# Two top-2 expert layers: results scattered to token order, loaded plainly, and one weight copy per tile

## What was changed

Rows in the sorted buffer get two more columns: the token's place in token order and its first expert. A tile's outputs are scattered by GpSimd, by an indirect DMA, to that place (the first or the second of the token's two, by whether the tile's expert is the first one); padding rows get places behind the tokens. Each collection loads its batch's results with one plain DMA on SyncE's queue, and the gathers, their indices and the chain that worked out result rows go. The first and the other weights of an expert, with its number, are one array and one tile buffer of four: VectorE copies all of an even tile, ScalarE all of an odd one, except that GpSimd copies an odd tile's first weights in layer 0. Row buffers go from four to eight. The diff, cut to its core:

```diff
@@ RouteVector.place
+        v.tensor_copy(R.rows[:, turn, :, C], W.token[:, bass.ds(b * TT, TT)])
+        v.tensor_copy(R.rows[:, turn, :, C + 1], R.best_f[:, :, 0])
         v.tensor_copy(R.row[:, turn, :, :], R.row_f[:, :, :]).then_inc(R.row_ready, 1)
-        v.tensor_copy(R.row_all[:, bass.ds(b * TT, TT), :], R.row_f[:, :, :]).then_inc(R.place_step, 1)
+        v.tensor_reduce(R.new[:, 0:E], R.chosen[:, :, 0:E].rearrange("p t e -> p e t"), AX.X, ALU.add).then_inc(R.place_step, 1)
...
@@ gather and collect_index go; collect_load
-def gather(pool, nc, R, W, b, turn, k, buf=0, bufs=1):
-    t, j = divmod(k, TOP)
-    if k == 0:
-        pool.wait_ge(R.index_ready, b + 1)
-        pool.sem_inc(W.passed, 1)
-        if begun(b + 1 - bufs):
-            pool.wait_ge(R.got_var, b + 1 - bufs)
-            pool.sem_inc(W.passed, 1)
-    pool.indirect_dma_start(R.got[buf][:, t, j, :], None, W.sorted_out[0:R.slots * P, :],
-                            bass.IndirectOffsetOnAxis(ap=R.got_row[:, turn, t, j:j + 1], axis=0)
-                            ).then_inc(R.gathered[buf], 16)
-def collect_index(dve, nc, R, b, turn):
-    nc.vector.tensor_copy(R.got_row[:, turn, :, :], R.row_all[:, bass.ds(b * TT, TT), :]).then_inc(R.index_ready, 1)
...
+    sp.dma_start(R.got[buf][:, :, :, :], W.token_out[bass.ds(b * (TOP * T), TOP * T), :]
+                 .rearrange("(t p j) c -> p t j c", p=P, j=TOP)).then_inc(R.got_loaded[buf], 16)
...
@@ Experts.__init__
-        self.w1 = sb("w1", [P, n, F])
-        self.tail = sb("tail", [P, n, R.chunks * C + R.chunks + C])
-        self.tile_w1 = sb("tile_w1", [P, 2, F])
-        self.tile_tail = sb("tile_tail", [P, 4, R.chunks * C + R.chunks + C])
-        self.rows = sb("rows", [P, 4, C])
+        self.b1, self.b2, self.number = F + R.chunks * C, F + R.chunks * (C + 1), F + R.chunks * (C + 1) + C
+        self.weights = sb("weights", [P, n, self.number + 1])
+        self.w1, self.tail = self.weights[:, :, 0:F], self.weights[:, :, F:self.number]
+        self.tile = sb("tile", [P, 4, self.number + 1])
+        self.rows = sb("rows", [P, 8, ROW])
+        self.ids = sb("ids", [P, 4], U32)
...
@@ w1_copied
+def w1_copied(R, X, k, i4):
+    if R.layer == 0 and k % 2 == 1:
+        return X.w1_copied, i4 * 2 + k // 2 + 1
+    return copied(X, k, i4)
...
@@ experts_tensor
-            pe.wait_ge(X.w1_ready, c + 2)
+            pe.wait_ge(*w1_copied(R, X, k + 1, i4))
...
@@ experts_scalar
-            nc.scalar.activation(X.tile_tail[:, (k + 2) % 4, :], X.tail[:, bass.ds(e, 1), :]
-                                 .rearrange("p a f -> p (a f)"), ACT.Copy).then_inc(X.tail_ready[k % 2], 1)
-        if is_slot(R, s - 2):
-            act.wait_ge(X.out_ready, c - 1)
-            act.sem_inc(W.passed, 1)
-            act.dma_start(W.sorted_out[bass.ds((s - 2) * P, P), :], X.out[:, (k - 2) % 4, :]
-                          ).then_inc(X.out_written[(k - 2) % 4], 16)
+            first = R.width if R.layer == 0 else 0
+            nc.scalar.activation(X.tile[:, (k + 2) % 4, first:], X.weights[:, bass.ds(e, 1), first:]
+                                 .rearrange("p a f -> p (a f)"), ACT.Copy).then_inc(X.copied[1], 1)
...
@@ experts_vector
-                v.tensor_copy(X.tile_tail[:, (k + 2) % 4, :], X.tail[:, bass.ds(e, 1), :]
-                              .rearrange("p a f -> p (a f)")).then_inc(X.tail_ready[k % 2], 1)
+                v.tensor_copy(X.tile[:, (k + 2) % 4, :], X.weights[:, bass.ds(e, 1), :]
+                              .rearrange("p a f -> p (a f)")).then_inc(X.copied[0], 1)
         if is_slot(R, s - 1):
+            b = (k - 1) % 4
             dve.wait_ge(X.down_full, c)
             if begun(s - 4):
-                dve.wait_ge(X.out_written[(k - 1) % 4], 4 * X.before + 16 * (i4 + (k - 1) // 4))
-            v.tensor_tensor(X.out[:, (k - 1) % 4, :], W.m_ps[:, (k - 1) % 2, 0:C],
-                            X.tile_tail[:, (k - 1) % 4, R.chunks * (C + 1):], ALU.add).then_inc(X.out_ready, 1)
+                dve.wait_ge(X.out_written[b], 4 * X.before + 16 * (i4 + (k - 1) // 4))
+                dve.sem_inc(W.passed, 1)
+            v.scalar_tensor_tensor(X.ids[:, b:b + 1], X.rows[:, (k - 1) % 8, C + 1:C + 2], X.tile[:, b, X.number:],
+                                   X.rows[:, (k - 1) % 8, C:C + 1], ALU.not_equal, ALU.add)
+            v.tensor_tensor(X.out[:, b, :], W.m_ps[:, (k - 1) % 2, 0:C], X.tile[:, b, X.b2:X.number],
+                            ALU.add).then_inc(X.out_ready, 1)
...
@@ experts_gpsimd
-            e = expert_of(pool, R, s + 2)
-            if begun(c + 1):
-                pool.wait_ge(X.up_full, c + 1)
+        if is_slot(R, s + 3) and R.layer == 0 and k % 2 == 0:
+            e = expert_of(pool, R, s + 3)
+            if begun(c):
+                pool.wait_ge(X.up_full, c)
                 pool.sem_inc(W.passed, 1)
-            nc.gpsimd.tensor_copy(X.tile_w1[:, (k + 2) % 2, :], X.w1[:, bass.ds(e, 1), :]
-                                  .rearrange("p a f -> p (a f)")).then_inc(X.w1_ready, 1)
-    tile_sweep(pool, R, body, 2)
+            nc.gpsimd.tensor_copy(X.tile[:, (k + 3) % 4, 0:R.width], X.weights[:, bass.ds(e, 1), 0:R.width]
+                                  .rearrange("p a f -> p (a f)")).then_inc(X.w1_copied, 1)
+        if is_slot(R, s - 1):
+            b = (k - 1) % 4
+            pool.wait_ge(X.out_ready, c)
+            pool.sem_inc(W.passed, 1)
+            pool.indirect_dma_start(W.token_out, bass.IndirectOffsetOnAxis(ap=X.ids[:, b:b + 1], axis=0),
+                                    X.out[:, b, :], None).then_inc(X.out_written[b], 16)
+    tile_sweep(pool, R, body, 3)
+    body(R.slots, R.slots, 0)
...
@@ experts_sync
+            if begun(s - 2):
+                sp.wait_ge(X.out_ready, c - 2)
+                sp.sem_inc(W.passed, 1)
+            sp.dma_start(X.rows[:, (k + AHEAD) % 8, :], W.sorted_in[bass.ds(row, P), :]
...
@@ result_rows goes
-def result_rows(dve, nc, R, W):
-    v, E = nc.vector, R.n
-    step = R.table_start + 9
-    gap, rows = R.gap[:, 0:E], R.row_all[:, :, :].rearrange("p t j -> p (t j)")
-    v.tensor_scalar(R.gap_i[:, 1, 0:E], R.gap_i[:, 0, 0:E], 7, None, ALU.logical_shift_right).then_inc(R.table_step, 1)
...
@@ table_gpsimd
+    nc.gpsimd.memset(W.pads[:, 0:R.n, :], 0.0).then_inc(W.pads_set, 1)
+    pool.wait_ge(W.pads_set, 2 * R.layer + 1)
+    pool.sem_inc(W.passed, 1)
+    nc.gpsimd.tensor_scalar(W.pads[:, 0:R.n, C:C + 1], W.numbers[:, 0:R.n].unsqueeze(2), 2.0 * P, W.token_first[:, 1:2],
+                            ALU.mult, ALU.add).then_inc(W.pads_set, 1)
+    pool.wait_ge(W.pads_set, 2 * R.layer + 2)
     pool.wait_ge(R.pad_ready, R.layer + 1)
     for e in range(R.n):
         pool.indirect_dma_start(W.sorted_in, bass.IndirectOffsetOnAxis(ap=R.pad_row[:, e:e + 1], axis=0),
-                                W.zeros[:, :], None).then_inc(R.padded, 16)
+                                W.pads[:, e, :], None).then_inc(R.padded, 16)
...
@@ number_experts
+def number_experts(dve, nc, R, X, W):
+    dve.wait_ge(X.weights_loaded, R.weights_loads)
+    nc.vector.tensor_copy(X.weights[:, :, X.number], W.numbers[:, 0:R.n]).then_inc(W.experts_numbered, 1)
...
@@ final sweep, GpSimd
-                for copy in range(TT * TOP):
-                    if has(b + 1):
-                        gather(pool, nc, R[1], W, b + 1, (k + 1) % 2, copy, (k + 1) % 2, 2)
-                    if has(b) and copy == TT * TOP - 1:
-                        collect_rstd(pool, nc, R[1], W, b)
+                if has(b):
+                    collect_rstd(pool, nc, R[1], W, b)
```

More of the change, by code:

```diff
@@ L550, in body @@
         for slot in range(SLOTS):
-            if slot == 0 and has(n + 3) and layer == 1:
-                collect_index(dve, nc, Q, n + 3, turn)
             groups = schedule[slot] if has(n + 1) else []
@@ L698, in body @@
                 scatter(pool, nc, R, W, n - 3, cur, slot - 8)
-            if 1 <= slot <= 8 and has(n + 3) and layer == 1:
-                gather(pool, nc, Q, W, n + 3, turn, slot - 1)
             if slot == 13 and has(n + 3) and layer == 1:
@@ L754, in body @@
         if has(n - 2):
-            b, src = n - 2, R.total[:, :, :] if layer == 0 else R.rows[:, nxt, :, :]
+            b, src = n - 2, R.total[:, :, :] if layer == 0 else R.rows[:, nxt, :, 0:C]
             if layer == 1:
@@ L785, in body @@
                 sp.dma_start(A.k_stack[rows, new, half, :, :], W.stack_dram[1, :, half]).then_inc(A.stack_loaded, 16)
-    sp.dma_start(W.sorted_in[R.n * REGION:R.n * REGION + R.n * P, :].rearrange("(e p) c -> p e c", p=P),
-                 spread(W.zeros[:, :], 1, [P, R.n, C])).then_inc(R.zeroed, 16)
+    spare = W.sorted_in[R.n * REGION:R.n * REGION + R.n * P, :].rearrange("(e p) c -> p e c", p=P)
+    sp.dma_start(spare[:, :, 0:C], spread(W.zeros[:, :], 1, [P, R.n, C])).then_inc(R.zeroed, 16)
+    sp.dma_start(spare[:, :, C:ROW], W.spare[:, 0:R.n, :]).then_inc(R.zeroed, 16)
     if begun(first):
@@ L807 @@
 MAX_E = 14
```

(129 more changed lines are left out.)

35 lines of the change are left out of this document (14 added, 21 removed).

## The computation

```python
x = x + _layernorm(_L0_attn_ref(_layernorm(x), ...))
x = x + _layernorm(_L0_ffn_ref(_layernorm(x), ...))
x = x + _layernorm(_L1_attn_ref(_layernorm(x), ...))
x = x + _layernorm(_L1_ffn_ref(_layernorm(x), ...))
...
def _L1_ffn_ref(h, gate_w, w1, b1, w2, b2):
    x = h.reshape(Bb * Ss, Dd)
    probs = jax.nn.softmax(x @ gate_w.T, axis=-1)
    top2_p, top2_i = jax.lax.top_k(probs, 2)
    w = top2_p / jnp.maximum(top2_p.sum(-1, keepdims=True), 1e-10)
    hh = jax.nn.gelu(jnp.einsum('nd,edf->nef', x, w1) + b1, approximate=False)
    all_out = jnp.einsum('nef,efd->ned', hh, w2) + b2
    n = jnp.arange(x.shape[0])
    moe_out = w[:, 0:1] * all_out[n, top2_i[:, 0]] + w[:, 1:2] * all_out[n, top2_i[:, 1]]
    return jnp.clip(x + moe_out, -100.0, 100.0).reshape(Bb, Ss, Dd)
```

## Baseline

| | before |
|---|---|
| median of 3 runs | 2726.76 us (2725.78 to 2728.68) |
| the profiled execution's own time | 2734.48 us |
| its span | 2732.7 us |
| its mean granted TensorE clock | 0.904 |
| busy: PE, PEld, DVE, ACT, POOL | 75%, 49%, 63%, 52%, 41% |
| chain that ended last | PE 43%, DVE 19%, issue 13%, POOL 9%, ACT 6%, DMA 4% |
| attention and routing, layer 0 | about 17 to 1044 us |
| experts, layer 0 | about 1044 to 1302 us |
| start of layer 1, to its first maxima on TensorE | about 1302 to 1372 us |
| experts, layer 1 | about 2335 to 2531 us |
| final collection | about 2531 to 2733 us |

### Its profile

One profiled execution on the slowest core, in us unless ns is written; L12 is line 12 of the kernel. 1 busy time (PEld: TensorE's weight loads), 2 busy tenths in 40 slices (PEclk: granted clock), 3 DMA queues, 4 the chain that ended last, 5 costly groups with the idle time before them and its releaser, 6 DMA issues.

```text
span 2732.7 us, 64218 instructions
## 1 busy us (share of the span) xinstructions
PE 2058.7 (75%) x17604; PEld 1336.3 (49%) x17788; DVE 1719.0 (63%) x5052; ACT 1409.8 (52%) x3258; POOL 1128.9 (41%) x1397
## 2 busy tenths in 40 slices
PE   1899999898999947999179988888888882788000
PEld 0355455444555547999135544544455541677000
DVE  3777777777777524343478877877777754444444
ACT  0366666565666615777126655556555661566000
POOL 1112444343433354333533345445454325322776
PEclk9899999999999958999579999999999995899555
DMA  5232234222332032222334333433334303233222
GB/s 147 62 100 66 68 97 104 71 68 80 91 100 69 26 101 61 69 69 66 92 87 116 87 88 107 115 84 91 83 102 111 80 25 109 84 96 94 85 85 80
DMA packets 232254, 233.42 MB, mean 85 GB/s; under 512 B 31324, under 2 KB 211996, under 8 KB 223740
## 3 DMA queue, kind: packets, MB, share of 16 engines
q1 hardware_dynamic: 172608, 176.42, 24.3%
q0 software_dynamic: 17088, 35.03, 4.7%
q10 hardware_dynamic: 42300, 18.78, 2.4%
HBM read 127.76 MB, written 103.42 MB: 85 GB/s over the span
## 4 chain that ended last, share of the span: by engine, by line
PE 43%; DVE 19%; issue 13%; POOL 9%; ACT 6%; DMA 4%; ACTq 3%; SPq 1%; DVEq 1%; another core or an unknown queue 0%; POOLq 0%
PE o_ps L196 7%; DVE neg_max L493 6%; PE m_ps L218 5%; PE s_ps L1363 5%; PE m_ps L1373 5%; PE s_ps L180 5%; POOL last_got_sb L1213 4%; PE m_ps L213 4%; PE s_ps L178 3%; DMA k_stack<-stack_dram 3%; PE misc L238 2%; ACT probs L377 2%; ACTq L1410 1%; PE misc L297 1%; ACT x_hidden L1395 1%
## 5 line engine op out<-in xcount | busy, mean ns | idle before, releaser
L493 DVE TENSOR_REDUCE neg_max<-m_ps 128x1 f32<-128x384 f32 (+3 forms) x1408 | 861.9, 638 | 336.3 <-PE m_ps L218 283.3
L377 ACT ACTIVATE probs<-s_ps 128x1024 f32<-128x1024 f32 (+3 forms) x1024 | 693.5, 702 | 435.5 <-PE s_ps L180 411.6
L218 PE MATMUL m_ps<-k_stack,q_stack 128*128 128x128 bf16 (+3 forms) x1984 | 496.7, 307 | 0.0
L213 PE MATMUL m_ps<-causal_sb,ident_sb 128*128 128x128 bf16 (+2 forms) x1408 | 356.9, 253 | 173.1 <-DVE neg_max L493 106.8
L180 PE MATMUL s_ps<-q_stack,k_stack 128*128 128x384 bf16 (+3 forms) x1928 | 477.4, 299 | 0.0
L178 PE MATMUL s_ps<-ident_sb,causal_sb 128*128 128x128 bf16 x2048 | 412.9, 222 | 36.0 <-ACT probs L377 18.5
L196 PE MATMUL o_ps<-probs,v_aug 128*32 128x512 f32 (+3 forms) x4096 | 382.9, 446 | 0.6
L1200 POOL DMA_INDIRECT sorted_in<-route_rows,route_row x256 | 255.6, 998 | 174.3 <-DVE route_row L1043 107.0
L1395 ACT ACTIVATE x_hidden<-s_ps,x_tile_tail 128x128 f32<-128x128 f32 x828 | 243.7, 367 | 103.0 <-PE s_ps L1363 63.3
L213 PEld LDWEIGHTS m_ps<-causal_sb,ident_sb 128*128 128x128 bf16 x1408 | 138.8, 99 | 318.2 <-DVE neg_max L493 239.0
L1459 POOL COPY x_tile_w<-x_w 128x512 f32 (+1 forms) x278 | 151.1, 544 | 307.6 <-PE s_ps L1363 307.6
(11 more groups left out here) (205 smaller groups left out, 2829.0 us busy)
## 6 DMA issues: line engine op xcount, KB each, us to landing
q_stack<-stack_dram SPq DMA_DIRECT2D x64, 512.0 KB, 7.4
k_stack<-stack_dram SPq DMA_DIRECT2D x64, 512.0 KB, 9.1
stack_dram<-part SPq DMA_DIRECT2D x64, 384.0 KB
x_rows<-sorted_in SPq DMA_DIRECT2D x278, 64.0 KB, 1.8
sorted_out<-x_out ACTq DMA_DIRECT2D x278, 64.0 KB, 1.6
stack_dram<-part SPq DMA_DIRECT2D x64, 256.0 KB
stack_dram<-part SPq DMA_DIRECT2D x64, 128.0 KB
kept_dram<-route_shared SPq DMA_DIRECT2D x16, 256.0 KB, 2.3
```

The lines of the kernel that those rows point to most:

```text
L213: mm(bank[:, :, keys - P:keys], W.ident16[:, :], W.causal[:, :].unsqueeze(1).to_broadcast([P, heads, P]), start=True, stop=False, skip_gro ...
L218: last = mm(bank[:, h - h0, :], A.q_stack[:, nxt, pair, qt * P:(qt + 1) * P], A.k_stack[:, nxt, half, pair, 0:keys], start=False, stop=(h ...
L377: do(A.probs[:, g % 4, :, 0:T - kt * P], W.s_ps[:, 2 * (g % 2):2 * (g % 2) + 2, 0:T - kt * P], ACT.Exp, scale=SCALE).then_inc(A.probs_read ...
L493: v.tensor_reduce(A.neg_max[:, ph, qt, h0:h0 + heads], W.m_ps[:, g % 2, 0:heads * (qt + 1) * P].rearrange("p (h k) -> p h k", h=heads), AX ...
```

## A guess before measuring

Three stretches were taken to matter: final collection, layer 1's start and the expert stages. Savings of 92 us against expert losses of 44 and 12 gave net 36 us off; predicted 2688 us, range 2635 to 2745.

## On the chip

New time over old: 1.0149, so slower.

The changed kernel takes 2768.05 us (median of 4 runs, 2763.34 to 2770.92) beside 2726.59 us before: a ratio of 1.0149, with a 95% interval of 1.0132 to 1.0167. It is slower by 41 us, 1.5%, clear of the noise. The two profiled executions, whose spans are 2732.7 and 2769.1 us, divide into stretches; they differ by 36.4 us, less than the medians, because the profiled execution before took 2734.48 us, 8 above its median, and the one after 2770.92, 3 above. An expert stage counts here from the start of its first multiplication by first weights to the end of its last matmul.

A forecast was written before the change was run, and what follows sets the result against it.

The forecast's parts named there:

- the last line: End of the forecast: 2688 us, range 2635 to 2745, chances 0.76 faster, 0.06 same, 0.18 slower.
- layer 1's expert stage: Expert stage of layer 1: VectorE's shorter copy also ends too late and GpSimd's scatter nearly fills tile time; 12 us lost.
- savings between the stages: Start of layer 1: 16 us saved on gathers, 6 us more without VectorE's chain that made result rows.
- The final collection: Last stretch, 2531 to 2733 us: plain loads save 4.0 us on each of 16 batches, 64 us, plus some 6.
- Layer 0's expert stage: VectorE's copy of 1157 columns ends after TensorE needs it; 0.65 us lost for each of 68 pairs, 44 us.
- Layer 1's shorter copy closes the same loop: Layer 1's experts: VectorE's copy there also holds up TensorE's multiplication; part of the 12 us loss.
- nearly fill a tile's time in layer 1: Layer 1's experts: GpSimd's scatter, 1.25 us per tile by the gathers, nearly fills tile time; within the 12 us loss.
- gathers at the start of layer 1: Start of layer 1: a 4 us load replaces 10 us of gathers, next two batches counted half; 16 us saved.
- the dropped chain of row operations: Start of layer 1: without VectorE's chain that turned rows into result rows, 6 us saved.
- The forecast's strongest way to slower: Both expert stages lose 0.95 us a pair, 132 us over 139 pairs, giving 2767 us; slower had chance 0.18.

## Looking back

### Why the prediction was wrong

The forecast was 2688 us, with 36 us off in its sum (off the median before that gives 2690.8, so the last line took some 3 us more than the sum); the span grew by 36.4 us instead. Of these 72 us between forecast and outcome, 50 lie in layer 1's expert stage and 23.5 in savings between the stages that did not come. The main cause of the measured outcome is that the copies which bring a tile's first weights come too late: with every copy made two tiles earlier, the same work took 2678.06 us instead of 2768.05, of which 84 us came back in the two expert stages, and it was faster than the kernel before (2724.38 on the same chip).

**The final collection was right.** The step said that without gathers only the hop to GpSimd for the reciprocal deviation stays, 4.0 us less on each batch and some 6 us at the start, 70 us in all. It measured 67.2: a batch went from 11.9 to 7.8 us, 58.1 us over the batches, with 9.1 ahead of the first; the 512 KB load lands in 4.2 us, hidden.

**Layer 0's expert stage was right, its size in part by luck.** The step took VectorE's longer copy from where it started before, found it ending behind the multiplication that now waits for it, and charged 0.65 us for a pair of tiles, 44 us. It measured 42.8, or 0.63 for a pair. The copy itself was shorter than forecast, 0.77 us where 0.90 to 1.15 was taken, and the operation that works out the tile's destination rows ahead of its output took 0.22 us as a rule. With VectorE's copies alone made earlier the stage fell from 303.2 to 268.6 us; with ScalarE's alone it stayed at 301.4. So the copies' lateness was 34.6 us of the 42.8; the other 8 stayed in every run that cured it, and no run isolates them.

**Layer 1's expert stage is the step that failed.** It said "Layer 1's shorter copy closes the same loop" (VectorE's copy ends behind the multiplication that needs it), put GpSimd's scatter beside it and took 12 us; the stage lost 62.0. The loop on VectorE was there, but a second loop was not priced. In layer 0 GpSimd copies an odd tile's first weights; in layer 1 nobody relieves ScalarE, which copies all 643 columns of an odd tile: 0.74 us, behind the activations of the tile before, which themselves wait for TensorE. The multiplication that needs the copy cannot start before them, and TensorE stood idle 91.7 us for it, where it had stood idle 32.1 us before the same multiplications in the kernel before. The diff shows it in one expression, the column at which ScalarE's copy begins: the width in layer 0, but 0 in layer 1. The runs share the loss out: making VectorE's copies earlier gives layer 1 nothing (257.6 us), ScalarE's alone gives 25.5 us, both give 49.4; with ScalarE's alone earlier, TensorE waits for VectorE's copy next. No run isolates the remaining 12.6 us of the 62. With both copies made earlier, the trace points to SyncE: TensorE waits for loads of sorted rows. SyncE issues one every 1.46 us (median), about the 1.47 us that the stage takes for a tile (208.6 / 142), and waits for nothing that the profile names. In the kernel before it issued one every 1.31 us; the change put one more wait, for an output, ahead of each of these loads.

**The scatter was not the cost.** The step that let it nearly fill a tile's time in layer 1 was harmless: with a plain store in its place the stages stayed at 301.0 and 257.7 us. It mattered in another way. With the first weights given back to GpSimd in both layers the time was 2703.55 us, because layer 1's copy and scatter together fill GpSimd (232.1 us for the stage), while layer 0 recovers to 269.0.

**The savings between the stages did not come.** The step took 16 us for gathers at the start of layer 1 and 6 for the dropped chain of row operations. From layer 0's last expert matmul to layer 1's first the changed kernel lost 1.5 us (1032.1 beside 1030.5). Five variants of it, changed in the expert stages alone, took 1022.8 to 1026.6 us there. So executions of the same code spread over 9 us, and beside the one execution before, these five saved 4 to 8 us, not 22. The traces show why, without a run that isolates it. The first load is indeed quick (4.5 us to landing), but SyncE issues it only after the constants of the attention, whose landing it waits for. After, from the timeline (SPq is SyncE's queue):

```profile
1346.50 0.40 SPq L785 DMA_DIRECT2D sorted_in<-zeros_sb  x1
1346.95 1.27 SPq L786 DMA_DIRECT2D sorted_in<-spare_sb  x1
1348.35 3.40 SPq L791 DMA_DIRECT2D stack_dram<-in_q_rows  x1
1351.79 0.59 SPq L792 DMA_DIRECT2D stack_dram<-in_k_rows  x1
...
1359.03 0.51 SPq L1252 DMA_DIRECT2D route_shared<-token_out  x1
...
1370.03 0.69 DVE L1235 TENSOR_TENSOR x_sb<-x_sb,route_shared 128x512 f32<-128x512 f32 x1
```

The stage ended at 1342.1, so the first batch is added to x 28.6 us later; before, that was 21.9 us (1302.0 to 1323.9), gathers and all, for GpSimd's gathers did not stand behind the constants. The constants themselves landed later too, 16.4 us after the stage instead of 9.2, behind a new store for the padding rows (L786). The dropped chain had not been on the path either. It ended at 2313.3 us, while GpSimd wrote the padding rows until 2327.0; the same scatters follow after, behind a new fill of their rows. Before, then after:

```profile
2312.97 0.29 DVE L1555 TENSOR_TENSOR row_all<-row_all,route_shift 128x128 f32<-128x128 f32 x1
...
2326.03 0.96 POOL L1563 DMA_INDIRECT sorted_in<-zeros_sb,route_pad_row  x1 [0.31 <-issue]
```

```profile
2348.03 1.63 POOL L1540 MEMSET probs<- 128x1820 f32 x1
...
2350.59 1.04 POOL L1548 DMA_INDIRECT sorted_in<-probs,route_pad_row  x1 [0.40 <-POOL probs L1543]
...
2367.07 0.95 POOL L1548 DMA_INDIRECT sorted_in<-probs,route_pad_row  x1 [0.30 <-issue]
```

The forecast's strongest way to slower, both expert stages losing 0.95 us a pair with all 92 us of savings kept, gave 2767 us. That the total was met is luck: the pairs lost 0.63 us in layer 0 and 0.87 (62.0 / 71) in layer 1, 105 us instead of 132, and 68 us of savings came.

### What to carry to other kernels

When a copy is merged, ask for each consumer how early it needs its part, and follow the new wait around every engine that holds such a copy, in every variant of the code (here one for each layer): the part needed first moved into the copies that were ready last, and one engine's was missed. If such a loop closes, try more buffers and an earlier copy before moving the work again: 84 us came back in the two expert stages here with no instruction made cheaper. And a saving in the shadow of another engine, or behind a queue that waits for something else, is worth nothing until that is moved too.

### What the runs showed of the hardware that was not expected

VectorE and GpSimd lengthen each other's instructions. In the changed kernel's layer 0 a scatter's issue on GpSimd takes 0.95 to 0.99 us in the 69 scatters that meet no weight copy of VectorE, but 1.43 us (median, 1.45 at most) in the 67 that do; in the rows below it is 1.23, and ends 0.12 us after the copy. The operation on VectorE that works out a tile's destination rows, 0.22 us as a rule, takes 0.85 (median of 19) when GpSimd's copy of first weights runs with it, and here it ends with that copy, at 1097.9. In layer 1, where VectorE's copy has 643 columns instead of 1157, the scatter takes 0.96 us (median) with a copy and without one. From layer 0's timeline:

```profile
1096.02 1.23 POOL L1456 DMA_INDIRECT token_out<-x_out,x_ids  x1 [1.08 <-DVE x_out L1432]
...
1096.37 0.76 DVE L1422 COPY x_tile<-x_weights 128x1157 f32 x1 [0.65 <-issue]
1097.05 0.85 DVE L1430 SCALAR_TENSOR_TENSOR x_ids<-x_rows,x_tile 128x1 uint32<-128x1 f32 x1
...
1097.25 0.62 POOL L1450 COPY x_tile<-x_weights 128x512 f32 x1
```

The Trainium skill, SBUF — State Buffer, section "SBUF: two separate sides", says that the two engines share a port pair by an exclusive lock, held for a whole instruction, which a VectorE instruction takes in a two-port mode or, against a GpSimd one that reads SBUF, with two SBUF inputs, and that an fp32 copy on VectorE keeps GpSimd from writing the descriptors of its DMAs. These layer-0 rows agree; the scatters of layer 1, which are not lengthened, do not show it, and no run here isolates what it costs the stage.
